# Two small casts and one bias sum moved from ScalarE to GpSimd, every step placed anew, and four unread TensorE products per pair

## The chip, the cores and the metric

The kernel runs on one core of one Trainium2 chip. The metric is the device time in microseconds, the median of several runs; lower is better. Every number here is from one chip, and the profile is one recorded execution of the same program.

## The reference

A transformer block for 16 batches of 256 tokens with 128 features. Six modulation vectors per batch come from a small product. What the change touches is in the attention half:

```python
h = _layernorm(x, axis=-1) * (1 + ca) + sa
Q = jnp.einsum('bsh,nhd->bnsd', h, Wq) + bq      # K, V likewise
qq = jnp.einsum('bnsd,ndq->bnsq', Q, Wc2q) + bc2q   # kq likewise
qn = jnp.linalg.norm(qq, axis=-1)
dots = jnp.einsum('bnsq,bntq->bnst', qq, kq)
fid = dots / jnp.maximum(qn[..., :, None] * kn[..., None, :], EPS_COS)
qw = fid * (1.0 + 0.1 * jnp.sin(fid * jnp.pi))
cw = jnp.einsum('bnsd,bntd->bnst', Q, K) / np.sqrt(HD)
probs = jax.nn.softmax(0.5 * qw + 0.5 * cw, axis=-1)
attn = (probs @ V) @ Wo + bo
x1 = _layernorm(h + attn, g1, beta1)
qm = (x1 @ W1 + b1) @ Wm + bm
qe = jnp.tanh(qm) * jnp.cos(qm * (jnp.pi / 4))
out = _layernorm(x1 + (qe @ Wqo + bqo) @ W2 + b2, g2, beta2)
x = x + ga * out
```

A second half adds a gated MLP on the layer norm of x (its butterflies are folded into two matrices during the first two pairs).

## The kernel before, in words

The 16 batches are worked in 8 pairs of two batches (512 tokens, four tiles of 128). Pairs 0 and 1 are written out (they also build the folded matrices), pairs 2 to 5 run in a loop of two bodies, pairs 6 and 7 are written out again. One body has 16 tiles of 128x1024: 8 cosine tiles (TensorE `cosines`, ScalarE sine, VectorE the first `prob`), then 8 dot tiles (TensorE `dots`, VectorE the second `prob`, ScalarE exponential). Between two tiles each engine does the steps that the tables `PLAN` and, for the last pair, `FINAL` give it. A token such as `A_hk+1` is step `A_hk` for the pair after the one whose tiles run; entry k of a table stands ahead of tile k (row 0 before the first, row 16 after the last). So three chains run beside the tiles: A (queries, keys, cosines of the next pair), P (attention output, norms and the small tanh and cosine stage of the pair before), T (the MLP of the pair before that). All engines take their instructions strictly in this written order and meet through semaphores: one late step holds back all behind it on its engine.

Names used below: `A_qk` is the cosine product, copied out to `qk`; `A_n2` on GpSimd squares away to inverse norms `rn` and scales `qn` (two instructions, the key side first); `A_hk` and `A_hq` write the leading float16 piece of `qn`, twice each, into `parts`; `A_lk` and `A_lq` on VectorE subtract it to get the rest; `A_tk` and `A_tq` are TensorE turns of `parts` into the bank `chainA`, which VectorE copies to `kf` and `qf`. `A_q`, `A_q1`, `A_q2`, `A_k`, `A_k1`, `A_k2` are the three bfloat16 pieces of queries and keys: a product on TensorE, then a copy on ScalarE, then the copy taken off the same bank. `A_hb` adds the output bias column to the modulated rows, for use in `P_u`. `P_rr`, `P_sin`, `P_tanh` are the range reduction (GpSimd), sine and tanh (ScalarE) of the small stage; `T_f0` to `T_f3` are the four MLP chunks with their Gelu, `T_out` the product back. `H0` to `H3` are the probability times value products, `E0` and `E1` their copies.

In the kernel before ScalarE does the two casts and the sum:

```python
elif step == "A_hb":
    act.wait_ge(s["h_ready"], n + 1)
    act.wait_ge(s["pr_bo"], 1)
    need(act, s["P_umm"], n - 1)
    fn(hb_F[q][:, :], h_F[q][:, :], ACT.Identity, bias=hb_col[:, :]).then_inc(s["hb_ready"], 1)
elif step in ("A_hk", "A_hq"):
    side = int(step == "A_hk")
    act.wait_ge(s["A_qn"], 2 * n + 2 - side)
    fn(parts[:, side, :, slice(0, 4, 2) if side else slice(0, 2), :],
       qn[:, side, :, :].unsqueeze(2).broadcast_to([P, T * H, 2, NQ]), ACT.Copy).then_inc(s["A_hi"], 1)
```

ScalarE's functions live in tables; a load is placed ahead of an instruction whose function the table in use lacks.

## Time and profile before

| what | value |
|---|---|
| median of 3 runs | 438.81 us (438.49 to 439.48) |
| the profiled execution: its own time, its span | 439.82 us, 437.2 us |
| busy: TensorE, VectorE, ScalarE, GpSimd | 358.9, 303.1, 293.3, 229.0 us |
| mean granted TensorE clock | 0.89 of full |
| first sine of pairs 1 to 7, us | 80.6, 129.4, 171.8, 216.9, 261.5, 306.1, 352.4 |

The span is from the first to the last instruction; the 2.6 us between it and the execution's own time lie around it. The distance between two first sines is one pair's time. Numbers in square brackets in a row are idle time of that engine just before, and what ended it. A row with x4 is four instructions with one start and one total.

### The profile page before, as it was taken

What the parts mean: (1) busy time and instruction counts of PE and PEld (TensorE: products, weight loads), DVE (VectorE), ACT (ScalarE), POOL (GpSimd) and SP (SyncE); (2) the same over time, 40 slices, a digit from 0 to 9 for tenths busy, and PEclk for the clock granted to TensorE, in tenths of its full rate; (3) what the DMA queues carried; (4) which work ended last, traced back from release to release, by engine and by line L of the source; (5) the groups of instructions that cost most, each with busy time, mean ns of one, the idle gap of its engine ahead of it and who ended that gap; (6) DMA issues with size and microseconds to landing.
All of it is one profiled execution on the core that took longest, in us unless ns stands there. A gap on an engine that the chain in (4) does not pass through costs nothing.

```text
span 437.2 us, 7938 instructions
## 1 busy us (share of the span) xinstructions
PE 358.9 (82%) x2531; PEld 250.5 (57%) x2550; DVE 303.1 (69%) x658; ACT 293.3 (67%) x397; POOL 229.0 (52%) x618
## 2 busy tenths in 40 slices
PE   7788687886888898869886997699859977898973
PEld 6767564685646575547463746374636454464743
DVE  3483899586767688867776877687667765584662
ACT  5033458556888788878787878787878686586320
POOL 7206672579567646853776467745771372261220
PEclk9598889999989599979897989798988896699998
DMA  5419820891052937463738263916492549020000
GB/s 97 127 24 126 125 68 3 111 178 26 1 83 44 116 96 96 62 87 97 90 48 102 84 88 52 112 69 94 56 97 63 94 45 115 0 73 1 25 1 28
DMA packets 45008, 31.78 MB, mean 73 GB/s; under 512 B 11504, under 2 KB 43531, under 8 KB 44972
## 3 DMA queue, kind: packets, MB, share of 16 engines
q1 hardware_dynamic: 44944, 31.34, 45.9%
q8 instruction: 17, 0.28, 0.3%
q14 instruction: 19, 0.16, 0.2%
q10 hardware_dynamic: 28, 0.01, 0.0%
HBM read 10.29 MB, written 2.13 MB: 28 GB/s over the span
## 4 chain that ended last, share of the span: by engine, by line
PE 39%; POOL 19%; DVE 18%; issue 10%; ACT 9%; SPq 1%; DMA 1%; POOLq 1%; DVEq 0%; ACTq 0%
PE chainX L806 6%; PE score L881 5%; DVE prob L1553 5%; PE av L905 3%; DVE prob L1549 3%; PE chainP L790 3%; POOL var L1668 3%; PE av L821 2%; ACT sines L1143 2%; DVE stat L1316 2%; PE chainP L789 2%; PE score L961 1%; PE chainX L821 1%; POOL rn L1696 1%; POOL slope L1692 1%
## 5 line engine op out<-in xcount | busy, mean ns | idle before, releaser
L1549 DVE SCALAR_TENSOR_TENSOR prob<-sines,score 128x1024 f32<-128x1024 f32 x64 | 77.3, 1217 | 27.8 <-ACT sines L1143 27.8
L1143 ACT ACTIVATE sines<-score 128x1024 f32<-128x1024 f32 x64 | 65.6, 1025 | 23.0 <-PE score L862 22.9
L1553 DVE SCALAR_TENSOR_TENSOR prob<-score,prob 128x1024 f32<-128x1024 f32 x64 | 75.5, 1215 | 5.6 <-PE score L881 5.3
L1146 ACT ACTIVATE prob<-prob 128x1024 f32<-128x1024 f32 x64 | 66.2, 1048 | 5.6 <-DVE prob L1553 5.4
L862 PE MATMUL score<-qf,kfpad 128*128 128x256 f16 x256 | 41.6, 288 | 15.0 <-DVE prob L1549 11.7
L881 PE MATMUL score<-qs,ks 128*128 128x256 bf16 x256 | 46.2, 320 | 8.2 <-ACT q_parts L1055 2.6
L881 PEld LDWEIGHTS score<-qs,ks 128*128 128x128 bf16 x256 | 26.4, 111 | 28.0 <-DVE prob L1549 8.0
L862 PEld LDWEIGHTS score<-qf,kfpad 128*128 128x128 f16 x256 | 25.4, 105 | 28.3 <-DVE prob L1549 19.0
L1658 POOL TENSOR_TENSOR agg<-stat 128x4 f32<-128x4 f32 x21 | 4.3, 204 | 64.2 <-DVE stat L1316 64.2
L905 PE MATMUL av<-prob,v_T 128*32 128x256 f32 x512 | 34.4, 407 | 1.1 <-ACT o_F L1077 0.8
L1055 ACT ACTIVATE q_parts<-chainA,cols 128x512 bf16<-128x512 f32 x24 | 16.3, 679 | 28.1 <-PE chainA L705 20.2
L806 PE MATMUL chainX<-wdn,g_F 128*128 128x128 f32 x224 | 26.8, 278 | 1.2 <-ACT g_F L1115 1.2
L806 PEld LDWEIGHTS chainX<-wdn,g_F 128*128 128x128 f32 x224 | 25.8, 193 | 1.5 <-ACT g_F L1115 1.5
L905 PEld LDWEIGHTS av<-prob,v_T 128*32 128x32 f32 x512 | 15.5, 117 | 17.5 <-issue 9.6
L1061 ACT ACTIVATE k_parts<-chainA,cols 128x512 bf16<-128x512 f32 x24 | 16.4, 683 | 10.7 <-PE chainA L714 8.4
L1668 POOL TENSOR_TENSOR var<-var,neg_half 128x4 f32<-128x4 f32 x21 | 21.3, 1014 | 1.6
L821 PE MATMUL chainX<-h_F,wup 128*128 128x512 f32 (+1 forms) x34 | 19.0, 643 | 2.8 <-ACT g_F L1115 2.6
L1316 DVE BATCH_NORM_STATS2 stat<-chainP 128x6 f32<-128x128 f32 x60 | 13.4, 284 | 11.1 <-PE chainP L790 10.2
L737 PE MATMUL chainA<-ident,parts 128*128 128x128 f16 x128 | 13.1, 264 | 7.7 <-DVE parts L1397 7.6
L821 PE MATMUL av<-h_F,wup 128*128 128x512 f32 (+1 forms) x26 | 18.2, 792 | 0.0
L1775 POOL TENSOR_TENSOR o_T<-o_T,x2c 128x512 f32<-128x512 f32 x7 | 8.9, 1270 | 17.1 <-DVE o_T L1491 17.1
L1115 ACT ACTIVATE g_F<-chainX,bup 128x512 f32<-128x512 f32 (+1 forms) x17 | 11.5, 674 | 8.2 <-PE chainX L821 8.1
(335 smaller groups left out, 873.7 us busy)
## 6 DMA issues: line engine op xcount, KB each, us to landing
qs<-q_parts SPq DMA_DIRECT2D x64, 128.0 KB, 4.8
ks<-k_parts SPq DMA_DIRECT2D x64, 128.0 KB, 5.1
rows<-gate_rows SPq DMA_DIRECT2D x8, 512.0 KB, 4.0
x_a<-in_L_attn_x SPq DMA_DIRECT2D x8, 256.0 KB, 5.9
kfpad<-kf SPq DMA_DIRECT2D x32, 64.0 KB, 2.5
x_p<-in_L_attn_x SPq DMA_DIRECT2D x8, 256.0 KB, 5.9
out<-o_T SPq DMA_DIRECT2D x7, 256.0 KB, 2.5
prob<-in_L_wmod SPq DMA_DIRECT2D x1, 384.0 KB, 4.3
```

What stands on the lines that cost most here:

```text
L806: last = mm(bank[:, P * t:P * t + P], g_F[:, c, P * t:P * t + P], wdn[:, c, :], start=c == 0, stop=c == CH - 1)
L821: mm(bank_up(h, c, alone)[:, toks(h)], wup[:, P * c:P * c + P], h2_F[:, toks(h)], start=True, stop=True)\
L862: last = mm(score[m % 2][:, 512 * u + S * k:512 * u + S * k + S], kfpad[q][:, h, S * b + P * k:S * b + P * k + P], qf[q][:, h // 4, S * b: ...
L881: last = mm(score[m % 2][:, at:at + S], keys, qs[q][:, h, S * b:S * b + S], start=True, stop=True)
L905: last = mm(av[32 * j:32 * j + 32, S * g:S * g + S], v_T[q][:, 2 * b + k, 4 * g + j, :], prob[:, 2 * w + j // 2, 512 * (j % 2) + S * k:512 ...
L1061: fn(k_parts[:, piece, :], ca_[:, :], ACT.Identity, bias=cols[:, BK_D:BK_D + 1]).then_inc(s["k_ready"], 1)
L1143: fn(sines[:, m % 2, :], score[m % 2][:, :], ACT.Sin, scale=SIN_SCALE).then_inc(s["sin_done"], 1)
L1146: fn(prob[:, m, :], prob[:, m, :], ACT.Exp, scale=0.05).then_inc(s["exp_done"], 1)
L1316: last = v.bn_stats(stat[c][:, t, :], tiles[t])
L1549: v.scalar_tensor_tensor(prob[:, m, :], sines[:, m % 2, :], 10.0, score[m % 2][:, :], ALU.add, ALU.mult).then_inc(s["tile_read"], 1)
L1553: v.scalar_tensor_tensor(prob[:, m, :], score[m % 2][:, :], 2.5, prob[:, m, :], ALU.mult, ALU.add).then_inc(s["tile_read"], 1)
L1668: g.tensor_tensor(spread, spread, neg_half[:, ts], ALU.pow).then_inc(sem(sem_agg, h), 1)
```

## The change

For every pair but the first, `A_hk`, `A_hq` and `A_hb` become GpSimd instructions: a tensor_tensor addition with a column of zeros or the bias column, broadcast over the row. The step tables of all four engines are new. Two filler steps stand in the TensorE table: `A_w0` (three products of 128x512, bfloat16, before `P_qm`) and `A_w3` (one, before `A_tq`); they write into `chainA`, and nothing reads them. For the first pair they are empty. SyncE's table is as before.

```diff
+FILL = {"A_w0": 3, "A_w3": 1}
 PLAN = {
-    "act": [..., "P_x1-1 A_hk+1", "A_hq+1 P_sin-1", "T_f2-2 T_f3-2 P_tanh-1", "A_hb+0", ...],
+    "act": [..., "", "P_x1-1", "T_f2-2 T_f3-2 P_sin-1 P_tanh-1", "", ...],
...
+                elif step in FILL:
+                    pe.wait_ge(s["A_qk1" if step != "A_w3" else "kf_ready"], n + 1)
+                    for i in range(0 if first(n) else FILL[step]):
+                        mm(ca_[:, :], neg_eye[:, :], q_parts[:, HI, :], start=True, stop=True)
...
-                elif step == "A_hb":
+                elif step == "A_hb" and first(n):
...
-                elif step in ("A_hk", "A_hq"):
+                elif step in ("A_hk", "A_hq") and first(n):
...
+                elif step == "A_hb" and not first(n):
+                    pool.wait_ge(s["h_ready"], n + 1)
+                    need(pool, s["P_umm"], n - 1)
+                    g.tensor_tensor(hb_F[q][:, :], h_F[q][:, :], hb_col[:, :].broadcast_to([P, TOK]), ALU.add)\
+                        .then_inc(s["hb_ready"], 1)
+                elif step in ("A_hk", "A_hq") and not first(n):
+                    side = int(step == "A_hk")
+                    pool.wait_ge(s["A_qn"], 2 * n + 2 - side)
+                    g.tensor_tensor(parts[:, side, :, slice(0, 4, 2) if side else slice(0, 2), :],
+                                    qn[:, side, :, :].unsqueeze(2).broadcast_to([P, T * H, 2, NQ]),
+                                    zero[:, :].unsqueeze(2).unsqueeze(3).broadcast_to([P, T * H, 2, NQ]), ALU.add)                        .then_inc(s["A_hi"], 1)
```

**ScalarE, from the sixth sine of a pair to its first exponential** (`sines` and `prob` are the tiles; `qm_sin`, `qm_tanh` the small stage). Before:

```order
L1143 ACTIVATE sines<-score 128x1024
L1087 ACTIVATE x_F<-chainP,cols 128x512
L1069 ACTIVATE parts<-qn 128x64x8
L1143 ACTIVATE sines<-score 128x1024
L1069 ACTIVATE parts<-qn 128x32x16
L1093 ACTIVATE qm_sin<-qm_r 128x32
L1143 ACTIVATE sines<-score 128x1024
L1115 ACT_TABLE_LOAD
L1115 ACTIVATE g_F<-chainX,bup 128x512
L1115 ACTIVATE g_F<-av,bup 128x512
L1097 ACTIVATE qm_tanh<-qm 128x32
L1146 ACT_TABLE_LOAD
```

With the change:

```order
L1148 ACTIVATE sines<-score 128x1024 x2
L1092 ACTIVATE x_F<-chainP,cols 128x512
L1148 ACTIVATE sines<-score 128x1024
L1120 ACT_TABLE_LOAD
L1120 ACTIVATE g_F<-chainX,bup 128x512
L1120 ACTIVATE g_F<-av,bup 128x512
L1098 ACT_TABLE_LOAD
L1098 ACTIVATE qm_sin<-qm_r 128x32
L1102 ACT_TABLE_LOAD
L1102 ACTIVATE qm_tanh<-qm 128x32
L1151 ACTIVATE prob<-prob 128x1024 x2
```

The two casts are gone, the small sine stands behind the last two Gelus, and there are three table loads where there were two.

**TensorE, from the last cosine tile to the third dot tile.** Before (L862 cosines, L737 the turns, L881 dots, L821 the MLP chunk, L806 `T_out`):

```order
L862 MATMUL score<-qf,kfpad 128x256 x4
L737 MATMUL chainA<-ident,parts 128x128 x8
L881 MATMUL score<-qs,ks 128x256 x4
L821 MATMUL av<-h_F,wup 128x512
L881 MATMUL score<-qs,ks 128x256 x4
L737 MATMUL chainA<-ident,parts 128x128 x8
L806 MATMUL chainX<-wdn,g_F 128x128 x16
```

With the change (L867 cosines, L731 the unread products, L784 `P_qm`, L826 the chunk, L742 the turns, L886 dots, L811 `T_out`):

```order
L867 MATMUL score<-qf,kfpad 128x256 x8
L731 MATMUL chainA<-q_parts,neg_eye 128x512 x3
L784 MATMUL chainP<-wfm,x_F 128x8 x4
L826 MATMUL av<-h_F,wup 128x512
L742 MATMUL chainA<-ident,parts 128x128 x8
L886 MATMUL score<-qs,ks 128x256 x8
L811 MATMUL chainX<-wdn,g_F 128x128 x16
L731 MATMUL chainA<-q_parts,neg_eye 128x512
L742 MATMUL chainA<-ident,parts 128x128 x8
```

`P_qm` and the last MLP chunk now stand ahead of the key turns, `T_out` ahead of the query turns, and the unread products in front of `P_qm` and of the query turns.

**GpSimd, behind the inverse norms.** Before (`qm_r` is the start of `P_rr`):

```order
L1713 TENSOR_TENSOR qn<-qk,rn 128x256 x2
L1731 TENSOR_TENSOR qm_r<-qm,eighth 128x32
L1732 TENSOR_SCALAR qm_n<-qm 128x32
```

With the change:

```order
L1729 TENSOR_TENSOR qn<-qk,rn 128x256 x2
L1722 TENSOR_TENSOR parts<-qn,zero 128x64x8
L1747 TENSOR_TENSOR qm_r<-qm,eighth 128x32
L1748 TENSOR_SCALAR qm_n<-qm 128x32
L1750 TENSOR_TENSOR qm_n<-qm_n,rounding 128x32
L1752 TENSOR_TENSOR qm_r<-qm_r,qm_n 128x32
L1678 TENSOR_TENSOR held<-neg_half 128x1
L1755 TENSOR_SCALAR qm_r<-qm_r 128x32
L1722 TENSOR_TENSOR parts<-qn,zero 128x32x16
```

The key cast waits for both `qn` instructions, and the query cast stands behind the range reduction. At the pair's end `A_k` and `A_k1` (TensorE and ScalarE) and `A_q2` (TensorE) are now ahead of the next pair's first sine instead of around it, and `A_k2` on ScalarE stands before that sine instead of behind it.

## Rows read from the trace of the kernel before

**Rows 1.** The page: TensorE's busy time, and its granted clock in 40 slices.

```profile
PE 358.9 (82%) x2531; PEld 250.5 (57%) x2550; DVE 303.1 (69%) x658; ACT 293.3 (67%) x397; POOL 229.0 (52%) x618
PEclk9598889999989599979897989798988896699998
```

**Rows 2.** Windows, one per pair: length, busy us, clock (PEclk), DMA share, GB/s.

```profile
80.60:129.40 48.80, 40.84 (x349) 31.62 (x354) 36.96 (x71) 32.74 (x48) 35.08 (x97) 0.97 0.46 73
129.40:171.80 42.40, 37.25 (x270) 25.29 (x268) 32.17 (x60) 35.63 (x48) 25.75 (x68) 0.88 0.57 87
171.80:216.90 45.10, 37.65 (x274) 24.98 (x268) 33.70 (x66) 35.61 (x49) 28.36 (x82) 0.89 0.58 85
216.90:261.50 44.60, 37.17 (x270) 24.85 (x268) 33.08 (x62) 35.50 (x48) 27.01 (x75) 0.89 0.53 82
261.50:306.10 44.60, 37.18 (x278) 24.72 (x273) 33.08 (x62) 35.67 (x49) 27.14 (x76) 0.89 0.54 82
306.10:352.40 46.30, 38.13 (x281) 24.75 (x275) 33.13 (x62) 35.98 (x50) 23.99 (x65) 0.89 0.56 80
```

**Rows 3.** Windows of TensorE within pair 4: length, busy, clock, DMA, GB/s.

```profile
229.00:233.00 4.00, 2.44 (x13) 1.00 1.19 121
...
236.50:241.50 5.00, 4.50 (x22) 0.50 0.18 40
...
252.10:255.50 3.40, 3.40 (x25) 0.50 0.00 0
```

**Rows 4.** Timeline of ScalarE in pair 4: start, length, instruction, [idle before].

```profile
216.87 1.01 ACT L1143 ACTIVATE sines<-score 128x1024 f32<-128x1024 f32 x1
...
219.70 0.60 ACT L1064 ACTIVATE v_T<-chainA 128x512 f32<-128x512 f32 x1 [0.76 <-PE chainA L725]
220.19 1.02 ACT L1143 ACTIVATE sines<-score 128x1024 f32<-128x1024 f32 x1
...
234.81 0.63 ACT L1069 ACTIVATE parts<-qn 128x512 f16<-128x512 f32 x1 [1.69 <-POOL qn L1713]
235.35 1.00 ACT L1143 ACTIVATE sines<-score 128x1024 f32<-128x1024 f32 x1
...
238.59 1.28 ACT L1115 ACT_TABLE_LOAD   x1
239.89 0.69 ACT L1115 ACTIVATE g_F<-chainX,bup 128x512 f32<-128x512 f32 x1
...
242.65 1.06 ACT L1146 ACTIVATE prob<-prob 128x1024 f32<-128x1024 f32 x1
...
258.49 1.05 ACT L1146 ACTIVATE prob<-prob 128x1024 f32<-128x1024 f32 x1
```

**Rows 5.** Timeline of GpSimd in pair 4.

```profile
221.44 1.28 POOL L1723 TENSOR_TENSOR xB<-x_p,rows 128x512 f32<-128x512 f32 x1
224.24 1.04 POOL L1708 TENSOR_TENSOR sq<-qk 128x512 f32<-128x512 f32 x1 [1.51 <-DVE qk L1373]
234.15 1.21 POOL L1713 TENSOR_TENSOR qn<-qk,rn 128x256 f32<-128x256 f32 x2 [0.17 <-POOL rn L1696]
```

**Rows 6.** Timeline of VectorE in pair 4.

```profile
225.20 0.88 DVE L1316 BATCH_NORM_STATS2 stat<-chainP 128x6 f32<-128x128 f32 x4
245.86 0.69 DVE L1491 TENSOR_TENSOR o_T<-chainX,rows 128x512 f32<-128x512 f32 x1 [1.80 <-PE chainX L806]
253.00 2.35 DVE L1553 SCALAR_TENSOR_TENSOR prob<-score,prob 128x1024 f32<-128x1024 f32 x2
```

**Rows 7.** Timeline of TensorE in pair 4.

```profile
226.24 1.02 PE L821 MATMUL av<-h_F,wup 128*128 128x512 f32 x2
236.22 1.03 PE L737 MATMUL chainA<-ident,parts 128*128 128x128 f16 x8 [1.54 <-DVE parts L1397]
238.58 1.91 PE L821 MATMUL av<-h_F,wup 128*128 128x512 f32 x2
260.17 0.39 PE L718 MATMUL chainA<-k_parts,neg_eye 128*128 128x512 bf16 x1 [0.26 <-ACT k_parts L1061]
```

More of the change, by code:

```diff
@@ L63 @@
 RSQRT_SEED = float(0x5F3759DF)
-A_STEPS = ("A_stats", "A_norm", "A_h", "A_hb", "A_qk", "A_n2", "A_hk", "A_lk", "A_tk", "A_hq", "A_lq", "A_tq",
+A_STEPS = ("A_stats", "A_norm", "A_h", "A_hb", "A_qk", "A_n2", "A_w0", "A_w1", "A_w2", "A_hk", "A_lk", "A_tk", "A_w3", "A_hq", "A_lq", "A_tq",
            "A_q", "A_q1", "A_q2", "A_k", "A_k1", "A_k2", "A_v")
```

14 rows, old and new, of tables (FINAL, PLAN) are left out of this document.

## The prediction

> **What bounds the kernel now.** The page comes first: no engine is full. TensorE is busy 82% of the span, ScalarE 67%, and TensorE's clock is granted below full in many slices [rows 1]. So I read the kernel pair by pair. A steady pair takes 42.4 to 46.3 us, in which ScalarE works 35.6 us, VectorE 33 us, GpSimd 24 to 28 us [rows 2]: each engine waits 5 us or more, and the order of the steps and the clock set the pair's time.
>
> I take pair 4 (216.9 to 261.5) as the pattern. Its windows show the clock at half level (1.2 GHz) twice: around 236.5 to 241.5 and 252.1 to 255.5 [rows 3]. Pair 2 takes 42.4 us where pairs 3 to 5 take 44.6 to 45.1 [rows 2]; its own windows show only the first of the two drops, and I read the 2 us between them as the price of the second. The reader is to see in rows 7 what half clock costs: the same MLP chunk takes 1.02 us at full level and 1.91 at half.
>
> The timeline of ScalarE gives the marks of a pair, counted from its first sine at 216.87 [rows 4]: second sine at 3.3, seventh sine at 18.5, first exponential at 25.8, last exponential at 41.6, next first sine at 44.7. VectorE ends its last tile (253.00 + 2.35) at 38.5 [rows 6]. Ahead of the seventh sine ScalarE waits 1.69 us for GpSimd's `qn` [rows 4]. So GpSimd's norm chain, from `sq` (224.24) to the end of the `qn` pair (235.36) [rows 5], is what ends last in the first half. In the second half VectorE waits 1.80 us for `T_out` [rows 6], which TensorE does after the half-clock stretch.
>
> **The change, part by part, on the marks of pair 4.**
>
> *Head.* `A_k2` on ScalarE leaves the place behind the first sine, and the value product can run while the table loads, so its 0.76 us of waiting and the copy's 0.57 go [rows 4]. Second sine at 2.0 instead of 3.3: 1.3 us earlier. All of chain A behind it moves with it; `P_u` no longer stands behind a cosine tile, so its statistics start 1.2 us earlier than 225.20, at 7.1 [rows 6].
>
> *GpSimd.* `xB` ends at 5.9 and `sq` starts at 7.4 after a wait of 1.51 [rows 5], so the engine is free for the earlier start. The norm chain behind the statistics keeps its length, and `qn` ends at 17.3 instead of 18.5. Then comes the new key cast. No row shows it on GpSimd. The nearest are `sq` (1.04) and `xB` (1.28), both 512 elements with two inputs [rows 5]; I take 1.2, because like `xB` it reads two different operands. The float16, twice repeated output could make it more, and I bound it at 2.5 from above, as if it ran at the pace of the two 256-element `qn` instructions twice over. It ends at 18.5; on ScalarE it would have ended at 18.6. So the key side is level. The range reduction (2.0 us) follows, then the query cast, which ends at 21.9. The bias sum (1.3) goes to a stretch behind the statistics of the next x, where GpSimd waits; if it were late it would delay only the next pair's `P_u`. In all 3.7 us per pair on an engine that idles 17.
>
> *ScalarE, middle.* The wait of 1.69 goes, and so do the two casts at 0.54 each (234.81 to 235.35) [rows 4]. One table load comes in, 1.28 us by its row, with the next instruction 0.02 behind it: 238.59 + 1.28 = 239.87 against 239.89 [rows 4]. Net 1.5 earlier. With the head's 1.3 and 0.4 of tile waits that shrink, the first exponential stands at 22.6 instead of 25.8. *The Trainium skill, "ScalarE: Activation LUTs", section "What ACT_TABLE_LOAD costs", counts about 2.66 us for each switch, since the engine also drains. Rows 4 show no such drain. By the page each of five pairs would take 1.38 us more, and the sum below would end 6.9 us higher.*
>
> *VectorE, second half.* It gets its first dot tile at 21.1, and from there works almost without a gap, since TensorE at full level has `T_out` done at 24.6: six more tiles, two copies, one cast remainder, `o_T`, one set of statistics. Last tile's end at 35.2 instead of 38.5. This needs the clock at full level in the middle. The three unread products have the form of the row at 260.17, 0.39 us alone, so at most 1.2 us together [rows 7], and lie where TensorE would wait for VectorE and ScalarE anyway, as does the fourth; with the last chunk too drawn in front of the key turns, TensorE's wait of 1.54 us ahead of them [rows 7] shrinks to about 0.7. If that cover failed, they would cost their 1.2 us in front of the turns. So I expect no drop there. If there is one, it costs 0.9 for the chunk, and half of 1.03 for the key turns and for a dot tile each [rows 7]: about 2 us.
>
> *Tail.* Before, ScalarE's last exponential starts 3.1 us behind VectorE's last tile; the chain to it is now `A_k`, `H0`, `A_k1`, `H1`, `E0` on TensorE: 2.0 behind. Last exponential 37.2. Then a copy, a table load, the sine as before (3.05): 40.2. The second drop, though, stands just behind `P_y`, which is unchanged, and now hits those five steps. If it lasts as long as before, 3.4 us at half level take 1.7 us of full-level work away [rows 3]: 41.9. For some 20 handovers of 0.02 to 0.05 us that the marks leave out I add 0.5: **42.4 us per steady pair**.
>
> *Sum.* Pairs 3 to 6 (45.1 + 44.6 + 44.6 + 46.3) [rows 2] gain 2.2, 2.2, 2.2 and, for its longer end, 2.4: 9.0. Pair 2, at 42.4, gains nothing. Pair 1 carries the folding of matrices on GpSimd; there the query cast stands behind two more of those blocks: 1 us lost out of 48.8. Pair 0 and pair 7 I put at 0, since their pace is the folding and the last pair's own chain, and neither gets shorter. That makes 439.8 − 8.0 = 431.8 for the profiled execution. The median of the three runs is 1.0 below that execution, so 430.8; I say 430.5.
>
> **The rivals.**
>
> *The middle drop stays (chance 0.15).* For it: four products are about 0.9 us in a pair of 42, and within 229 to 233 TensorE was busy 2.44 of 4.00 us at full level and still dropped a few us later [rows 3]. Against it: three other pieces of work move into the same stretch. Then the five steady pairs each give back 1.8: 431 + 9 = 440, no change within the noise. *The Trainium skill, "TensorE: Matmul & The Clock Gate", section "HAM oscillation — how this bites in real kernels", ties the drop to idle gaps of the array. In rows 7 the gap at the drop is 1.54 us. By the page's reading a gap is what matters, and the products would help only by filling one.*
>
> *GpSimd becomes the bound, slower (0.18).* If the head's gain doesn't arrive (a late `x2`, a queue that reaches `sq` late because `xB` and `P_x2` wait), the key cast ends at 18.5 + 1.2 = 19.7 or more, 1.2 us later than on ScalarE, and the turns, the `kf` copy and all behind them move with it. It decides from the point at which `sq` starts later than 7.4 − 1.2 = 6.2 behind the first sine. Price: 1.2 us in six pairs, and 0.3 for the table load that then no longer lies in a wait: 439 + 6 × 1.2 + 5 × 0.3 = 448; with half the head's gain, 443. I say 446.
>
> *Both drops go (0.12).* The tail's new order packs TensorE more closely. Then a steady pair takes 42.4 − 1.7 = 40.7, and five of them 8.5 us less: 422.
>
> *The table switch costs the page's 2.66 us (0.03).* 437.5. Rows 4 speak against it.
>
> **How the numbers follow.** The forecast has 0.50, with its own range 425 to 436 from the cast's bounds (1.04 to 2.5, of which 1.3 per pair would show: +7, less where it is hidden) and from pairs 0, 1 and 7 (±2). What no case names has 0.02. The range 420 to 445 takes in all but the far side of the rival in which GpSimd binds, and what lies beyond the double gain. A difference of 0.2%, 0.9 us, is about what a measurement of this kernel can tell. Faster: 0.49 of the forecast, 0.12, 0.03, a third of the staying drop, 0.01: 0.70. Same: 0.08. Slower: 0.22.
>
> **What would show it.** In the profile of the changed kernel: a steady pair of 42.4 us; second sine 2.0 us behind the first; GpSimd's `parts` at about 1.2 us, ending at 18.5; six table loads per pair of 1.28 us; first exponential at 22.6; the clock at full level from the seventh sine to the end of `T_out`, and still a stretch at half level behind `P_y`. The prediction is wrong if `sq` still starts at 7.4 behind the first sine, if the turns wait for GpSimd by more than 1 us, or if the clock is at 0.50 while `T_out` or the dot tiles ahead of it run.

## The result: 426.7 us instead of 439.1

The changed kernel takes 426.73 us in the median of four runs (425.44 to 429.85). The kernel before takes 439.14 on the same chip. The ratio is 0.972, with a 95% interval of 0.966 to 0.978. On a second chip six runs of it came to a ratio of 0.977 (0.974 to 0.981). The forecast was 430.5 with a range of 420 to 445. So sign and range held, and the gain of 12.4 us was half as large again as the 8.3 that the forecast has below the median shown there.

The profiled execution takes 429.85 us with a span of 426.7 (before 439.8 and 437.2). It is the slowest of the four, so the rows below account for 10 of the 12.4 us. The page of the changed kernel, busy time:

```profile
PE   352.0 (82%) x2551; PEld 246.8 (58%) x2578; DVE 301.9 (71%) x658; ACT 289.7 (68%) x381; POOL 248.4 (58%) x639
```

Busy times hardly move against [rows 1]. GpSimd works 19 us more and ScalarE only 4 us less, because it loads more tables. What went is waiting and half clock. The windows of the changed kernel, one per pair (length, busy us, clock, DMA, GB/s), answer to [rows 2]; the first is pair 0, the last is pair 7 with the end:

```profile
34.30:87.00 52.70, 40.50 (x327) 30.14 (x328) 35.96 (x63) 25.77 (x32) 32.06 (x75) 0.90 0.62 82
87.00:134.10 47.10, 40.38 (x317) 31.34 (x319) 33.08 (x62) 30.59 (x44) 33.88 (x91) 0.89 0.47 73
134.10:174.90 40.80, 35.63 (x272) 24.24 (x274) 32.90 (x63) 35.59 (x46) 28.28 (x74) 0.96 0.55 86
174.90:215.80 40.90, 35.54 (x271) 24.02 (x273) 33.02 (x63) 35.59 (x47) 29.58 (x79) 0.96 0.60 91
215.80:257.20 41.40, 35.69 (x272) 23.93 (x274) 33.03 (x63) 35.48 (x47) 30.22 (x83) 0.96 0.62 92
257.20:300.10 42.90, 37.22 (x271) 24.26 (x273) 32.89 (x63) 35.56 (x47) 30.60 (x80) 0.92 0.60 88
300.10:344.00 43.90, 37.44 (x268) 24.33 (x269) 33.60 (x66) 35.27 (x47) 26.14 (x67) 0.92 0.49 79
344.00:426.70 82.70, 63.60 (x408) 41.59 (x412) 47.38 (x147) 44.07 (x67) 27.03 (x61) 0.95 0.18 33
```

Every pair from 2 on is shorter, and the clock rises from 0.88 or 0.89 to 0.92 and 0.96. Pair 4's ScalarE work is the same to 0.1 us (35.50 before, 35.48 now): two casts and a sum went out, and table loads came in. Pairs 0 and 1 together are *longer*: 100.0 us where before they took 94.9 (measured as in the summary below).

ScalarE in pair 4 of the changed kernel, which answers to [rows 4] (marks below are counted from 215.79):

```profile
215.79 1.00 ACT L1148 ACTIVATE sines<-score 128x1024 f32<-128x1024 f32 x1
...
217.65 1.03 ACT L1148 ACTIVATE sines<-score 128x1024 f32<-128x1024 f32 x1
...
230.17 1.02 ACT L1148 ACTIVATE sines<-score 128x1024 f32<-128x1024 f32 x1 [0.20 <-PE score L867]
...
234.93 0.68 ACT L1120 ACTIVATE g_F<-av,bup 128x512 f32<-128x512 f32 x1
235.63 1.28 ACT L1098 ACT_TABLE_LOAD   x1
236.93 0.23 ACT L1098 ACTIVATE qm_sin<-qm_r 128x32 f32<-128x32 f32 x1
237.17 1.28 ACT L1102 ACT_TABLE_LOAD   x1
...
238.60 1.04 ACT L1151 ACTIVATE prob<-prob 128x1024 f32<-128x1024 f32 x1
...
254.12 1.05 ACT L1151 ACTIVATE prob<-prob 128x1024 f32<-128x1024 f32 x1
```

Second sine 1.9 behind the first, first exponential at 22.8, last at 38.3. The wait of 1.69 for `qn` is gone.

GpSimd there, for [rows 5]:

```profile
221.43 1.28 POOL L1739 TENSOR_TENSOR xB<-x_p,rows 128x512 f32<-128x512 f32 x1
222.67 1.04 POOL L1713 TENSOR_TENSOR sq<-qk 128x512 f32<-128x512 f32 x1
...
231.65 1.22 POOL L1729 TENSOR_TENSOR qn<-qk,rn 128x256 f32<-128x256 f32 x2 [0.17 <-POOL rn L1701]
232.82 1.03 POOL L1722 TENSOR_TENSOR parts<-qn,zero 128x512 f16<-128x512 f32 x1
...
242.61 1.04 POOL L1717 TENSOR_TENSOR hb_F<-h_F,hb_col 128x512 f32<-128x512 f32 x1
```

VectorE and TensorE, for [rows 6, 7]:

```profile
222.68 0.88 DVE L1321 BATCH_NORM_STATS2 stat<-chainP 128x6 f32<-128x128 f32 x4
...
242.43 0.68 DVE L1496 TENSOR_TENSOR o_T<-chainX,rows 128x512 f32<-128x512 f32 x1
```

```profile
233.19 1.10 PE L826 MATMUL av<-h_F,wup 128*128 128x512 f32 x2
234.68 0.62 PE L742 MATMUL chainA<-ident,parts 128*128 128x128 f16 x8 [0.38 <-DVE parts L1402]
...
236.25 3.74 PE L811 MATMUL chainX<-wdn,g_F 128*128 128x128 f32 x32
```

The key turns take 0.62 instead of 1.03, the last chunk 1.10 instead of 1.91, and both run at full level. `o_T` waits for nothing where it waited 1.80. The only half-clock stretch of pair 4 stands behind `P_y`. Windows of the changed kernel within it:

```profile
240.00:247.00 7.00, 6.37 (x42) 4.04 (x41) 5.83 (x6) 5.74 (x7) 6.32 (x15) 1.00 0.33 104
247.00:250.80 3.80, 3.80 (x14) 2.07 (x13) 2.63 (x6) 1.63 (x2) 1.78 (x8) 0.55 0.43 118
```

Pair 4 does not stand for all the others here. In pairs 2 and 3 the half-clock stretch lies in the middle, from 17.5 and 17.7 us behind the first sine, across the last chunk, the key turns and the first dot tiles, and none lies behind `P_y`. Windows and timeline of TensorE in the changed kernel, pairs 2 and 3:

```profile
151.70:155.00 3.30, 3.30 (x15) 0.50 0.68 129
192.70:195.90 3.20, 3.20 (x16) 0.50 0.60 125
```

```profile
149.61 0.61 PE L867 MATMUL score<-qf,kfpad 128*128 128x256 f16 x4 [1.26 <-DVE prob L1554]
...
151.52 1.98 PE L826 MATMUL av<-h_F,wup 128*128 128x512 f32 x2
```

The prediction named a clock of 0.50 under the dot tiles ahead of `T_out` as a sign of being wrong. It is so in these two pairs of this profile; `T_out` itself runs at full level.

### The profile page after: what moved, and what is told of

Its sections match the earlier page's. It is cut to its first block, busy times and chain, and to the rows that moved or that the text cites. A ratio compares the mean times of both kernels' runs of the same rounds, so it can differ in the third digit from the quotient of the medians.

```text
span 426.7 us, 7984 instructions
## 1 busy us (share of the span) xinstructions
PE 352.0 (82%) x2551; PEld 246.8 (58%) x2578; DVE 301.9 (71%) x658; ACT 289.7 (68%) x381; POOL 248.4 (58%) x639
## 4 chain that ended last, share of the span: by engine, by line
PE 45%; DVE 18%; ACT 13%; POOL 11%; issue 9%; SPq 1%; DMA 1%; POOLq 0%; ACTq 0%; DVEq 0%
PE chainX L811 6%; PE score L886 4%; PE av L910 4%; DVE prob L1554 4%; DVE prob L1558 4%; PE chainP L795 3%; ACT sines L1148 3%; PE chainA L715 2%; ACT prob L1151 2%; PE score L867 2%; PE av L683 2%; PE chainA L742 2%; PE chainX L826 2%; PE chainA L698 2%; PE chainP L794 2%
## 5 line engine op out<-in xcount | busy, mean ns | idle before, releaser
L1148 ACT ACTIVATE sines<-score 128x1024 f32<-128x1024 f32 x64 | 64.7, 1022 | 25.2 <-PE score L867 24.8
L867 PE MATMUL score<-qf,kfpad 128*128 128x256 f16 x256 | 38.7, 283 | 16.5 <-DVE prob L1554 16.5
L886 PE MATMUL score<-qs,ks 128*128 128x256 bf16 x256 | 41.5, 302 | 4.9 <-DVE prob L1558 4.7
L867 PEld LDWEIGHTS score<-qf,kfpad 128*128 128x128 f16 x256 | 23.8, 102 | 33.4 <-DVE prob L1554 25.6
L886 PEld LDWEIGHTS score<-qs,ks 128*128 128x128 bf16 x256 | 26.0, 109 | 19.6 <-DVE prob L1558 7.6
L811 PE MATMUL chainX<-wdn,g_F 128*128 128x128 f32 x224 | 26.4, 276 | 1.6 <-ACT g_F L1120 1.6
L811 PEld LDWEIGHTS chainX<-wdn,g_F 128*128 128x128 f32 x224 | 25.6, 192 | 2.0 <-ACT g_F L1120 1.8
L910 PEld LDWEIGHTS av<-prob,v_T 128*32 128x32 f32 x512 | 14.2, 111 | 20.2 <-issue 11.4
L826 PE MATMUL chainX<-h_F,wup 128*128 128x512 f32 (+1 forms) x34 | 18.4, 623 | 0.9 <-ACT g_F L1120 0.8
L397 POOL TENSOR_TENSOR up_diag<-pair_eye,dn_cols 128x128 f32<-128x128 f32 x24 | 10.8, 482 | 13.0 <-PE chainP L666 13.0
L826 PE MATMUL av<-h_F,wup 128*128 128x512 f32 (+1 forms) x26 | 15.7, 692 | 0.0
L966 PE MATMUL score<-ident 128*128 128x128 f32 x80 | 13.8, 332 | 2.3 <-POOL ident L1626 1.9
```

Of the source, the lines that this page charges most:

```text
L811: last = mm(bank[:, P * t:P * t + P], g_F[:, c, P * t:P * t + P], wdn[:, c, :], start=c == 0, stop=c == CH - 1)
L826: mm(bank_up(h, c, alone)[:, toks(h)], wup[:, P * c:P * c + P], h2_F[:, toks(h)], start=True, stop=True)\
L867: last = mm(score[m % 2][:, 512 * u + S * k:512 * u + S * k + S], kfpad[q][:, h, S * b + P * k:S * b + P * k + P], qf[q][:, h // 4, S * b: ...
L886: last = mm(score[m % 2][:, at:at + S], keys, qs[q][:, h, S * b:S * b + S], start=True, stop=True)
L910: last = mm(av[32 * j:32 * j + 32, S * g:S * g + S], v_T[q][:, 2 * b + k, 4 * g + j, :], prob[:, 2 * w + j // 2, 512 * (j % 2) + S * k:512 ...
L1148: fn(sines[:, m % 2, :], score[m % 2][:, :], ACT.Sin, scale=SIN_SCALE).then_inc(s["sin_done"], 1)
```

## The experiments

The profile of pair 4 showed the forecast's marks nearly everywhere. It did not show which part of the change had earned them, because the casts, the order and the products came together. So the runs take the parts out one by one, and put them in one by one. All were timed in five rounds beside the kernel before. A summary comes first: "0+1" is the time from pair 0's mark to that of pair 2 in the profiled execution (the mark is the one-element ScalarE instruction `idle` just ahead of a pair's first sine), "2 to 6" from there to pair 7, "rest" the remainder to the end of the span. "clock" is the mean over all runs of the kernel.

| kernel | median us | ratio (95%) | 0+1 | 2 to 6 | rest | clock |
|---|---|---|---|---|---|---|
| before (profiled once) | | 1 | 94.9 | 223.0 | 85.0 | 0.895 to 0.906 |
| changed, again (chip A) | 427.3 | 0.977 (0.974 to 0.981) | 98.6 | 205.2 | 84.1 | 0.930 |
| changed, no products (A) | 429.6 | 0.981 (0.978 to 0.984) | 97.9 | 211.3 | 85.7 | 0.919 |
| before, with products (A) | 438.5 | 1.000 (0.998 to 1.003) | 95.4 | 223.2 | 82.4 | 0.915 |
| changed, ScalarE does all (A) | 426.9 | 0.976 (0.972 to 0.980) | 98.3 | 206.0 | 83.4 | 0.947 |
| before, move alone (B) | 443.4 | 1.007 (1.004 to 1.011) | 99.1 | 224.5 | 84.1 | 0.904 |
| changed, old seam (B) | 435.5 | 0.986 (0.981 to 0.991) | 99.9 | 212.9 | 85.7 | 0.927 |
| before, new seam (B) | 435.5 | 0.991 (0.988 to 0.994) | 94.8 | 218.0 | 85.4 | 0.912 |
| changed, first pair mended (B) | 429.8 | 0.977 (0.973 to 0.981) | 100.2 | 209.9 | 83.0 | 0.924 |
| changed, casts split (C) | 428.8 | 0.980 (0.975 to 0.985) | 98.7 | 208.5 | 84.2 | 0.924 |
| changed, products ahead of `P_y` (C) | 429.2 | 0.980 (0.975 to 0.984) | 101.7 | 206.4 | 85.7 | 0.946 |
| changed, sine ahead of chunks (C) | 444.6 | 1.016 (1.010 to 1.021) | 97.4 | 220.8 | 86.9 | 0.918 |
| own order while folding (D) | 425.3 | 0.965 (0.961 to 0.969) | 94.8 | 208.5 | 84.3 | 0.933 |

The kernel before took 438.1, 439.8, 438.1 and 439.5 us on chips A to D, so ratios are compared across chips, and medians only within one. The ratio is not formed from the two medians, and differs from their quotient by up to 0.4%. Each kernel has one profile, so a difference of 1 or 2 us between two entries of a column can be the clock of that execution: the changed kernel's own two profiles have 100.0 and 98.6, and 209.9 and 205.2.

### The unread products

```diff
-FILL = {"A_w0": 3, "A_w3": 1}
+FILL = {"A_w0": 0, "A_w3": 0}
```

> The changed kernel without its unread products (3 and 1 per pair become 0 and 0), every other instruction in its place. They are 24 of 0.38 us or less and only filled TensorE's waits. Theory (they keep the clock up across the wait for the first turns): the drop to half speed between marks 18 and 30 of a pair returns in pairs 2 to 5, 1 to 1.6 us each, 431 to 435 us. Rival (the new order alone keeps TensorE busy enough, since P_qm and the last up chunk now stand there): 425 to 428 us, granted clock of pairs 3 and 4 still 0.96.

It fell between the two. The median is 2.3 us above the changed kernel's on the same chip, and the two intervals overlap (0.978 to 0.984 and 0.974 to 0.981). Pairs 2 and 3 stayed as they were (39.9 and 40.6 us). In pair 4, which took 43.6, the clock fell while the key turns ran, as it does in pairs 2 and 3 of the changed kernel's first profile. Windows and TensorE's timeline of the run without products:

```profile
212.80:256.40 43.60, 37.64 (x268) 24.67 (x269) 33.08 (x63) 35.57 (x47) 31.41 (x84) 0.88 0.61 89
```

```profile
231.68 1.03 PE L742 MATMUL chainA<-ident,parts 128*128 128x128 f16 x8 [0.51 <-DVE parts L1402]
232.51 1.81 PE L886 MATMUL score<-qs,ks 128*128 128x256 bf16 x8
```

The table gives all half-clock stretches of the steady pairs, from the granted clock in each profile: where each starts behind the pair's first sine, and in brackets its length where that is not 3.4 us.

| kernel | pair 2 | pair 3 | pair 4 | pair 5 | pair 6 |
|---|---|---|---|---|---|
| before | 13.5 (10.2) | 18.9 (6.8), 35.9 | 18.2 (6.8), 35.2 | 17.9 (6.8), 35.0 | 17.8 (6.8), 34.8 |
| before, with products | 13.5 (10.2) | 22.0, 35.6 | 21.4, 35.0 | 21.2, 34.9 | 17.6 (6.8), 34.7 |
| changed, no products | 13.1 | 17.5 | 17.9, 31.5 (6.8) | 11.8, 18.7 | 17.9, 31.6 (6.8) |
| changed | 17.5 | 17.7 | 31.4 | 31.0 (6.8) | 12.0, 32.4 |
| changed, again | 12.7 | 13.2 | none | 31.6 | 17.4 |

Over these five pairs that is 51 us at half level before the change, 34 with the new order and the move but no products, and 24 and 14 in the two profiles of the changed kernel. So a third went without any filling, the products some more, and no kernel of this table is free of the drop in the middle. Most of the gain in time is there without the products.

The reverse: the same products in the old order, three ahead of `A_tk`, one ahead of `A_tq`.

```diff
-"A_tk+1", "T_f3-2", "A_tq+1 T_out-2"
+"A_w0+1 A_tk+1", "T_f3-2", "A_w3+1 A_tq+1 T_out-2"
...
```

> The kernel before with the unread products alone: three ahead of the key's first turns, one ahead of the query's; casts and order as before. Theory (clock and order each give a part): the drop ahead of the turns goes in the steady pairs, 431 to 435 us. Rival (before, TensorE stands for over 2 us at several places there, so three products change nothing): 438 to 440 us, clock of pair 4 still 0.88 to 0.90.

The rival had the time right: 438.5 us, nothing gained. Its clock was wrong, for that did rise, from 0.906 to 0.915 over all runs, and from 0.89 to 0.92 in pair 4. The pair stayed at 44.6 us, as in [rows 2]. Windows around the middle drop of pair 4, first two of this run, then two of the kernel before:

```profile
236.00:240.00 4.00, 2.11 (x19) 1.32 (x19) 2.61 (x4) 2.86 (x5) 3.16 (x9) 1.00 0.93 141
240.00:244.00 4.00, 4.00 (x20) 2.10 (x19) 3.68 (x8) 3.95 (x6) 0.62 (x3) 0.57 0.00 0
```

```profile
234.00:238.00 4.00, 1.97 (x17) 1.33 (x17) 2.41 (x4) 2.67 (x5) 3.21 (x9) 0.63 0.99 147
238.00:242.00 4.00, 4.00 (x19) 2.36 (x18) 3.69 (x7) 3.95 (x6) 0.45 (x2) 0.52 0.00 0
```

The products took away the first half of the drop only, in which TensorE stands half of the time anyway. The second half, in which it works without a gap, is still there, and `T_out` starts 25.0 us behind the first sine where it started at 25.1. It would be too much to say that the clock in the middle costs nothing in the old order. In the run with the new seam alone (below) that second half is missing in pair 4, and so is the tail's drop. That pair takes 41.6 us, while its two neighbours, which have both, take 44.3 and 44.7.

### The move itself

All three moved instructions back on ScalarE, in the new order and with the products: the casts behind the seventh and eighth sine, the sum behind the first exponential.

```diff
-"P_x1-1", "T_f2-2 T_f3-2 P_sin-1 P_tanh-1", "",
+"P_x1-1 A_hk+1", "A_hq+1 T_f2-2 T_f3-2 P_sin-1 P_tanh-1", "A_hb+0",
...
```

> The changed kernel with its order and its unread products, but both leading-piece casts and the bias sum back on ScalarE (casts behind the seventh sine and the eighth, as before; the sum between the exponentials). ScalarE gets some 1.04 + 0.5 + 0.7 us per pair back, GpSimd loses 3.1 us. Theory (the move is worth about 1 to 1.5 us per steady pair because ScalarE's chain from the first sine to the last exponential sets the pair): 432 to 437 us. Rival (the new order and the clock gave it all, the engine of the casts nothing): 425 to 428 us.

The rival held: 426.9 us. For comparison, the changed kernel once more on that chip:

> The changed kernel itself, for a comparison with the three others on one chip. Either theory: 425 to 429 us.

427.3 us. In time, the move that gives the change its name is worth nothing in the new order that can be measured here. Pair 4 of both runs ran at full level throughout. Windows, first ScalarE doing all, then the changed kernel:

```profile
214.20:255.10 40.90, 34.52 (x272) 23.34 (x274) 32.78 (x63) 36.92 (x50) 26.44 (x76) 1.00 0.60 90
```

```profile
213.80:253.80 40.00, 34.24 (x272) 23.24 (x274) 32.88 (x62) 35.51 (x46) 29.42 (x79) 1.00 0.61 92
```

At equal clock the move does save 0.9 us, in this one pair of one profile each. With the casts on ScalarE the last chunk's activation comes later, and TensorE waits for it ahead of `T_out`, as this row of the run with ScalarE doing all shows (in the changed kernel `T_out` starts without a wait):

```profile
235.53 3.84 PE L811 MATMUL chainX<-wdn,g_F 128*128 128x128 f32 x32 [1.13 <-ACT g_F L1120]
```

The saving is given back by the clock. Over six runs of each, the granted clock is 0.937 to 0.957 with the casts on ScalarE and 0.924 to 0.939 with them on GpSimd. Pairs 2 to 6 of the run with ScalarE doing all have 1.00 in every window; those of the changed kernel's first profile have 0.92 to 0.96. I have seen this relation, but made no run that shortens a pair and holds the clock down, so why the quicker order keeps the lower clock stays open.

The move in the *old* order:

```diff
-"act": "P_x1-1 A_hk+1", "A_hq+1 P_sin-1", "T_f2-2 T_f3-2 P_tanh-1", "A_hb+0"
+"act": "P_x1-1", "P_sin-1", "T_f2-2 T_f3-2 P_tanh-1", ""
-"pool": "P_u-1 A_n2+1 P_rr-1"
+"pool": "P_u-1 A_n2+1 A_hk+1 P_rr-1 A_hq+1"
...
```

> The kernel before with the three moved instructions alone: key cast, range reduction, query cast on GpSimd behind qn, the bias sum on GpSimd behind the statistics of the next x; order of everything else as before, no unread products. ScalarE then has one table load more per pair, since no cast lies between the sine of the range reduction and the chunks. Theory that the run with all three back on ScalarE leaves (the order gave the gain, the engine of the casts next to nothing): 436 to 441 us. Rival (the move helps by 1 us per pair, and the new order lost that elsewhere): 431 to 435 us. Second rival (on the old marks GpSimd is late: the key cast ends 0.5 to 1 us later than on ScalarE): 441 to 446 us.

443.4 us, slower by 0.7%. This lies within the second rival's range, and what it names is there: in pair 4 the key cast ends 19.5 us behind the first sine, where on ScalarE it ended at 18.6, and the key turns start 1.0 us later. A second wait comes with it. GpSimd has the range reduction behind the key cast, and in the old order ScalarE has that sine (`P_sin`) ahead of the eighth cosine tile. ScalarE's timeline in this run:

```profile
240.40 1.02 ACT L1143 ACTIVATE sines<-score 128x1024 f32<-128x1024 f32 x1
245.78 0.23 ACT L1093 ACTIVATE qm_sin<-qm_r 128x32 f32<-128x32 f32 x1 [4.36 <-POOL qm_r L1750]
245.94 1.02 ACT L1143 ACTIVATE sines<-score 128x1024 f32<-128x1024 f32 x1
```

ScalarE stands 4.36 us ahead of a 0.23 us instruction (before: 0.52), and a cosine tile waits behind it. Taking two casts off an engine made it wait for the engine that got them. Of the longer wait only 1.0 us is GpSimd's being later (the range reduction ends at 21.5 instead of 20.5); the rest is ScalarE's being there earlier, which delays nothing. The table loads stay at five per pair, not one more as expected. By this profile most of the loss is not in the steady pairs at all: pairs 2 to 6 take 1.5 us more than before, pairs 0 and 1 take 4.2 more.

### The sixth table load

The new order avoids this wait by putting `P_sin` behind the last two chunks, at the price of one more load. Undone by half, with all else as changed:

```diff
-"T_f2-2 T_f3-2 P_sin-1 P_tanh-1"
+"P_sin-1 T_f2-2 T_f3-2 P_tanh-1"
```

> The changed kernel with the sine of the range reduction on ScalarE ahead of the last two chunks instead of behind them, so that a steady pair loads five tables, not six. Theory (a load costs its 1.28 us on ScalarE, but VectorE and TensorE set the second half, as the run with the casts on ScalarE showed with a first exponential 1.4 us later in a pair no longer): 0 to 1 us less, ratio 0.975 to 0.978. Rival (ScalarE's chain sets the pair): 1.28 in five or six pairs, ratio 0.960 to 0.965.

Neither: 444.6 us, 1.6% slower than before the change. The order with five loads costs far more than the one with six. ScalarE and TensorE of this run:

```profile
239.63 0.23 ACT L1098 ACTIVATE qm_sin<-qm_r 128x32 f32<-128x32 f32 x1 [2.82 <-POOL qm_r L1755]
239.88 1.28 ACT L1120 ACT_TABLE_LOAD   x1
```

```profile
242.49 3.84 PE L811 MATMUL chainX<-wdn,g_F 128*128 128x128 f32 x32 [2.30 <-ACT g_F L1120]
```

The chunks stand behind a wait of 2.82 us, `T_out` waits 2.30 us for them, and the query turns stand behind `T_out`. `T_out` starts 22.9 us behind the first sine, where it starts at 20.5 in the changed kernel, and at full clock the pair takes 42.5 us where 40.0 is possible. Pairs 2 to 6 take 220.8 us instead of 205 to 210. Moving this one word of ScalarE's table loses more than the whole gain. What ScalarE waits for is the end of GpSimd's range reduction, and the key cast of 1.03 us is only a part of what stands ahead of that; no run has this order with the casts on ScalarE.

### The seam of two pairs, and the middle

Old seam in the changed kernel: `A_q2`, `A_k` and `A_k1` on TensorE again in entries 0 and 1 of the next pair, `A_k1` and `A_k2` on ScalarE around the first sine.

```diff
-"pe": ["H1-1", "", "A_k2+0 H2-1 H3-1 P_o0-1 A_v+0 P_o1-1 A_h+1", ..., "P_y-1 A_q2+1", "", "A_k+1 H0+0 A_k1+1"],
+"pe": ["A_q2+0 H0-1 H1-1 A_k+0", "A_k1+0", "P_o0-1 A_k2+0 H2-1 H3-1 A_v+0 P_o1-1 A_h+1", ..., "P_y-1", "", ""],
-"act": ["A_k2+0", "E1-1 A_v+0", ..., "A_k+1", "A_k1+1 E0+0", ""],
+"act": ["A_k1+0", "A_k2+0 E1-1 A_v+0", ..., "", "E0+0 A_k+1", ""],
...
```

> The changed kernel with the order at the seam of two pairs as before: A_q2, A_k, A_k1 of the next pair on TensorE behind the dot tiles and the first cosine tile, A_k1 and A_k2 copies on ScalarE around the first sine; the middle of a pair, casts and unread products as changed. Theory (the seam gives half or more: 1.4 us at the head and 1 at the tail of a steady pair): 433 to 438 us, second sine again 3.2 behind the first. Rival (the middle, with P_u ahead of a tile and the chunks ahead of the turns, gave it): 427 to 430 us.

> The kernel before with the seam's new order alone, as the run with the old seam has it the other way: casts on ScalarE, middle of the pair and products as before. Theory (seam gives half or more): 428 to 433 us. Rival (the middle gave it): 436 to 439 us.

435.5 us both. The first undoes and the second adds the same thing, and by the ratios each finds 0.9% for it: 0.977 against 0.986, and 1.000 against 0.991. By medians on chip B it is 5.7 us in the changed kernel (429.8, the run of the next section with the same ratio as the changed kernel, against 435.5) and 4.4 in the kernel before. The second sine moves as expected: 3.3 behind the first with the old seam, 1.9 with the new. The first run lies in its theory's range. The second lies between both of its ranges: its theory asked for half or more of the gain and got a third to two fifths. Two pairs of the second run, by their windows:

```profile
215.50:257.10 41.60, 35.45 (x271) 23.53 (x271) 32.80 (x62) 35.39 (x48) 26.20 (x71) 0.96 0.55 85
257.10:301.30 44.20, 37.42 (x269) 24.39 (x269) 32.91 (x62) 35.60 (x48) 27.94 (x80) 0.88 0.59 86
```

The rest is the middle, by difference, as no run has the new middle alone: from 0.991 (new seam alone) to 0.976 (new seam, new middle, products, casts on ScalarE) are 1.5%, of which the products have 0.3 or so.

### The first two pairs

Two places were changed: TensorE takes `A_k2` ahead of the eighth folding step (in the changed kernel ScalarE waits 3.20 us for it ahead of the table load and the first sine of pair 1), and GpSimd makes the sixth step's matrices behind the query cast.

```diff
-"pe": ["H1-1", "", "A_k2+0 H2-1 ...", ...],
+"pe": ["H1-1", "A_k2+0", "H2-1 ...", ...],
-"pool": {..., (0, 3): "up3 up4", (0, 4): "up5", ...},
+"pool": {..., (0, 3): "up3 up4", (0, 8): "up5", ...},
```

> The changed kernel with two places of the first pair mended: TensorE takes A_k2 ahead of the eighth folding step instead of behind it (entry 1 instead of 2 in every pair), and GpSimd makes the matrices of the sixth folding step behind the query cast, not ahead of it. Theory (pair 0 is 6.6 us longer in the changed kernel since ScalarE's first sine of pair 1 stands behind A_k2, and that behind the 3.74 us folding step; and the query's turns behind a GpSimd step that waits for TensorE): 3 to 5 us less, 422 to 424 us. Rival (the folding on VectorE and TensorE sets pair 0's end, the marks only move): 426 to 428 us.

Nothing: 0.977, as before the mending. Pair 0's mark comes 3.3 us earlier and pair 1 takes 3.5 us more. The first sine does come earlier (83.85 instead of 86.97), but the second stands at 88.89 instead of 88.82. Only the mark moved, and the rival was right. Pair 1 looks like the place, since its folding matrices stand on GpSimd behind the key cast and the range reduction, and TensorE waits for them. But the kernel before has that wait too. TensorE in pair 1, before and changed:

```profile
105.92 1.16 PE L682 MATMUL av<-wdn,up_diag 128*128 128x128 f32 x8 [2.02 <-POOL up_diag L396]
```

```profile
108.95 2.08 PE L683 MATMUL av<-wdn,up_diag 128*128 128x128 f32 x8 [2.23 <-POOL up_diag L397]
```

It is 2.23 with all casts on ScalarE too, so it can explain 0.2 us at most. A wait that does come with the change is in pair 0, in TensorE's queue ahead of the fourth unread product:

```profile
67.63 0.39 PE L731 MATMUL chainA<-q_parts,neg_eye 128*128 128x512 bf16 x1 [2.56 <-DVE kf L1412]
```

Every run with the new middle and the products has it at 2.56, and without the products 3.25 us stand ahead of the query turns instead. The kernel before, and the last run of this section, have nothing of the kind there. What it costs was not tested by itself.

The next run put the casts back on ScalarE for the operands made in pairs 0 and 1 alone (ScalarE's table has them again as well):

```diff
+        def folding(n):
+            return isinstance(n, int) and n <= 2
-                elif step in ("A_hk", "A_hq") and first(n):
+                elif step in ("A_hk", "A_hq") and folding(n):
...
```

> The changed kernel with the key and query casts on ScalarE while the matrices are folded (for the next pair's operands made in pairs 0 and 1), on GpSimd from then on; the bias sum stays on GpSimd. Theory (with all three on ScalarE the first two pairs took 98.3 us against 99.9 with them on GpSimd, while steady pairs with them on GpSimd took 40.0 to 41.5 against 40.8; the two effects cancel): 2 to 3 us less than the changed kernel's ratio of 0.977 gives, ratio 0.970 to 0.973, first two pairs 98 us or less. Rival (both effects are scatter of the clock): ratio 0.975 to 0.979.

The first two pairs still took 98.7 us, and the ratio is 0.980: the theory of two effects that cancel is not borne out in this form. With the new middle in place, the casts are not what costs. Last, a table of its own for pairs 0 and 1 (`FOLDING`): middle, casts and sum there as before, the new seam, and everything as changed from pair 2 on.

```diff
-    for token in (FINAL if at == PAIRS - 1 else PLAN)[engine][k].split():
+    for token in (FINAL if at == PAIRS - 1 else FOLDING if at in (0, 1) else PLAN)[engine][k].split():
...
```

> The changed kernel with a table of its own for pairs 0 and 1: there the middle of the pair, the casts and the bias sum stand as before (with the new seam), and everything from pair 2 on as changed. Theory (the first two pairs lose 3.5 to 5 us in the changed kernel because the new middle and GpSimd's casts stand in the way of the folding; the run with the new seam alone took 94.8 us for them, the changed kernel 98.5 to 99.9): first two pairs 95 to 96 us, ratio 0.965 to 0.971, faster than both kernels. Rival (a lost microsecond there is taken back later, as in the two runs that mended single places): ratio 0.975 to 0.979.

94.8 us for the two pairs, and a ratio of 0.965. Its interval ends at 0.969: below the changed kernel's second measurement (0.974 to 0.981), but not clear of the first (0.966 to 0.978). At 425.3 us it beats the kernel before (439.5 on that chip). The changed kernel did not run on that chip, so that it beats this one too rests on the ratios and on the 5 us in the profile. In pair 1 the clock is at full level in this run's window, where it is 0.89 in the changed kernel's:

```profile
84.30:129.10 44.80, 36.29 (x315) 28.38 (x317) 33.27 (x62) 32.44 (x48) 34.03 (x94) 1.00 0.44 72
```

The run with the new seam alone has the same there, 44.6 us at full level.

Set side by side, the "0+1" column answers more than any one of these runs:

| pairs 0 and 1, us | casts on ScalarE | casts on GpSimd |
|---|---|---|
| old middle | 94.9 (before), 95.4 (with products), 94.8 (new seam), 94.8 (last run) | 99.1 (move alone) |
| new middle | 98.3 (ScalarE does all), 98.7 (casts split, the sum on GpSimd) | 100.0 and 98.6 (changed), 97.4 to 101.7 (five others) |

Either of the two costs 3.4 to 4.2 us there, and both together hardly more. So taking back one alone shows nothing, and both have to go.

### The drop behind `P_y`

```diff
...
                     pe.wait_ge(*due("P_qeF", n + 1, h))
+                    for i in range(4 if h is None else 0):
+                        mm(bank[:, :], neg_eye[:, :], q_parts[:, HI, :], start=True, stop=True)
```

> The changed kernel with four more unread 128x512 products, right ahead of P_y, whose products have nine rows only and behind which the clock drops. They write the bank that P_y then starts anew. Theory (the tail's drop comes from what TensorE does from the query's turns to P_y, and more work there keeps the clock): the stretch at half level behind P_y goes, 1 to 1.5 us per steady pair, ratio 0.964 to 0.972. Rival (the products lie on the path of P_y, whose end VectorE waits for, and cost what they give): ratio 0.976 to 0.983.

The theory had the clock right and the time wrong. The mean clock rises to 0.946, and pairs 2 to 6 all take 40.8 to 42.7 us. TensorE's timeline of this run:

```profile
247.62 0.61 PE L888 MATMUL score<-qs,ks 128*128 128x256 bf16 x4 [0.59 <-DVE prob L1560]
248.07 1.03 PE L794 MATMUL chainP<-q_parts,neg_eye 128*128 128x512 bf16 x4
...
251.80 1.04 PE L888 MATMUL score<-qs,ks 128*128 128x256 bf16 x8
```

The dot tile behind `P_y` runs at full level (8 dot products in 1.04 us, where the changed kernel takes 1.91). The drops in the middle are gone as well: pairs 2 to 6 have none. But the four products lie on the path and cost about 1 us, so pairs 2 to 5 take 40.9 us at full clock, where 40.0 is possible. What a drop costs, set against the one changed pair without any (40.0, pair 4 of its second profile), is of the same size: pairs with one drop of 3.4 us take 40.5 to 40.9 where it lies in the middle and 41.4 to 41.6 where it lies behind `P_y`. (Without any products, pair 2 takes 39.9 with a drop in the middle, so a part of the former may be what the products themselves take.) The ratio of 0.980 is not distinguishable from the changed kernel's.

## Why the forecast was right, point by point

The time was right, and the order was right as its source in part; the move was not, and luck has a share, since errors of several us cancel in the sum.

*The head.* Second sine forecast at 2.0, measured 1.9. The seam, which does this, is worth 0.9%, or 4 to 6 us, by two runs; I had given the head 1.3 us in each of four pairs, 5 us.

*GpSimd.* The cast takes 1.03, not 1.2. `qn` ends at 17.1 (forecast 17.3) and the key cast at 18.1 (18.5). `sq` starts at 6.9, later than the 6.2 from which my slower rival was to decide, and nothing was lost. The rival's point was badly chosen. In the kernel before GpSimd waits 0.89 us between `sq` and the statistics' chain, and that wait took up the delay: now `sq` ends at 7.9, the statistics (forecast to start at 7.1, measured 6.9) at 7.8, and GpSimd goes on without a wait. The query cast ends at 21.0; the recorded 21.9 is 21.7 by its own terms. The rival's mechanism did come in the old order, where the key cast ends 1.0 us later on GpSimd, and GpSimd's work does cost in pairs 0 and 1, where I had charged it with 1 us.

*ScalarE's middle.* First exponential forecast at 22.6, measured 22.8; six loads per pair at 1.28 each, with the next instruction 0.02 us behind (235.63 + 1.28, next at 236.93), so nothing of the rival with 2.66 us. "Net 1.5 earlier" was right as a mark and wrong as a gain. I counted it through to the pair's end, and this is the step of the mechanism that failed. The run with ScalarE doing all has its first exponential 1.4 us later and a pair only 0.9 us longer at equal clock, and no longer in the median. What the move of `P_sin` behind the chunks buys I had not priced at all. I had put the chunk's place down to TensorE's clock, while its worth is that `T_out` is not late.

*The clock.* I expected no drop between the seventh sine and the end of `T_out`. Pairs 4 and 5 of the first profile have none there, pairs 2 and 3 have one of 3.4 us (before: 10.2 and 6.8), and pair 6 has one at 12.0. The tail's stayed in pair 4 as forecast, doubled in pair 5, and is absent in pairs 2 and 3. So one sign of being wrong that I had named did show, and the pairs in question gained all the same: 40.8 and 40.9 us. My cause, the products, has 0.3 to 0.5% of 2.3%, and none in the old order. I had also read the kernel before wrongly: pair 2 has one drop where the others have two, but it lasts 10.2 us, as long as their two together. So the 2 us by which it is shorter are not the price of a second drop, but at most of where the drop lies. The Trainium skill, "TensorE: Matmul & The Clock Gate", section "HAM oscillation — how this bites in real kernels", ties the drop to gaps of the array. Here the longest gap in the stretch ahead of the tail's drop is 0.59 us, and the run with four products ahead of `P_y` has the same gap of 0.59 and no drop. So filling work helped without closing a gap. In the middle the gap ahead of the same products is 1.26 us in pair 2, which drops behind it, and 1.23 in pair 4, which does not. A gap of this size does not tell the two apart.

*VectorE and the tail.* Last dot tile ends at 35.6 (forecast 35.2), last exponential at 38.3 (37.2), next first sine at 41.4 (42.4). The miss of 1.0 is the allowance of 2.2 on top of the marks: without a drop they end at 40.2, and the one changed pair without any takes 40.0, so of the 0.5 for handovers nothing came. The drop, charged with 1.7, costs 1.4 by that pair (41.4 against 40.0).

*The sum.* Pairs 3 to 6 gained 11.4 us instead of 9.0; pair 2 gained 1.7 instead of 0; pair 7 and the end 2.2 instead of 0; pairs 0 and 1 lost 5.0 instead of 1. So 6.3 us more gain than forecast stand against 4.0 more loss. The term most mis-sized is the last. I looked for the folding's price at one place on GpSimd (two blocks ahead of the query cast), but the new middle as a whole and the casts on GpSimd are each enough to cost it. It does not lie in one pair: against the last run the changed kernel is 2.5 us behind at the second sine of pair 1 and 5.0 at the first sine of pair 2. The last run, with the old middle and the old casts there, gets the 5 us back. It doesn't show which step of the middle does it.

## What to carry to other kernels

When a change moves work between engines *and* rewrites the order for it, test the order with the work left in place: here order and products had the whole gain, and the move in the old order cost 0.7%. Put back *all* that may be at fault before judging one part: in pairs 0 and 1 casts and middle each cost the same 4 us, and taking back one of them showed nothing. A 0.2 us instruction that waits for another engine has the price of everything queued behind it, so a 1.28 us table load that lets ready work go first can be the cheapest step in the program. Price the first and last rounds of a loop on their own trace, and give them an order of their own if other work runs there.

## What the runs showed of the hardware

A 128x512 float32 to float16 cast on GpSimd takes 1.03 to 1.04 us although it writes each value twice. So does the bias sum in the same shape (1.04), while `xB` with two full operands takes 1.28. On ScalarE the cast takes 0.63.

What a drop to half level costs depends on its place. In the changed kernel's two profiles one of 3.4 us goes with 0.5 to 0.9 us in the middle of a pair and 1.4 to 1.6 behind `P_y`. In the old order taking away the half of a drop in which TensorE is busy 2.11 of 4.00 us gained nothing.

The granted clock and the time don't go together from kernel to kernel: 0.947 and 426.9 us, 0.930 and 427.3, 0.946 and 429.2, and, with the products in the old order, 0.915 and no gain on 0.906.
